# Second scores ahead of the weights' turning, spread row work, and idle matmuls at three places

**Trace summary.** The page is one execution under the profiler, slowest core; times in us unless marked ns, Lnnn a source line. Parts: engine busy times, 40 slices in busy tenths (PEclk is TensorE's granted clock), DMA queues, the critical chain, the costliest instruction groups (busy, mean ns, idle before and its releaser), DMA issues.

```text
span 523.4 us, 11050 instructions
## 1 busy us (share of the span) xinstructions
PE 484.4 (93%) x3381; PEld 433.9 (83%) x3382; DVE 294.6 (56%) x685; ACT 223.7 (43%) x613; POOL 207.6 (40%) x304
## 2 busy tenths in 40 slices
PE   2699999999989989999999999999789999999995
PEld 1578888888778889999999999998679898989884
DVE  0477988888852463422212222121599998998754
ACT  1148778677651113122221222210367665666631
POOL 4468778778620042222222222211242343432222
PEclk9999999999995699999999999999999999999999
DMA  7999704108051165665565655631400000000001
GB/s 187 272 322 311 239 10 154 49 10 262 20 193 37 56 211 195 208 190 178 205 214 207 200 171 200 217 106 39 160 2 2 11 10 20 11 20 21 11 22 40
DMA packets 50810, 65.35 MB, mean 125 GB/s; under 512 B 4926, under 2 KB 42298, under 8 KB 50778
## 3 DMA queue, kind: packets, MB, share of 16 engines
q1 hardware_dynamic: 44954, 56.09, 34.2%
q0 software_dynamic: 2416, 6.43, 3.5%
q10 hardware_dynamic: 3408, 2.44, 1.4%
HBM read 57.73 MB, written 7.21 MB: 124 GB/s over the span
## 4 chain that ended last, share of the span: by engine, by line
PE 76%; DVE 9%; issue 6%; ACT 3%; SPq 2%; DMA 2%; POOL 1%; DVEq 0%; ACTq 0%; POOLq 0%
PE o_ps L708 15%; PE o_ps L526 11%; PE score_ps L697 8%; PE pt_ps L697 8%; PE pt_ps L510 6%; PE in_ps L487 6%; PE out_ps L606 5%; PE score_ps L568 4%; PE out_ps L541 2%; PE out_ps L591 2%; DVE mx_sb L1185 2%; PE score_ps L564 2%; DVE s_sb L1194 1%; DMA gb<-n_L_ffn_expert_bias_dram 1%; PE in_ps L683 1%
## 5 line engine op out<-in xcount | busy, mean ns | idle before, releaser
L708 PE MATMUL o_ps<-wide,hT 128*128 x368 | 83.3, 379 | 0.7 <-DVE ys_sb L1363 0.7
L526 PEld LDWEIGHTS o_ps<-vblk,pt_sb 124*128 124x128 f32 x640 | 79.6, 194 | 4.6 <-ACT pt_sb L741 3.2
L526 PE MATMUL o_ps<-vblk,pt_sb 124*128 124x51 f32 x640 | 79.4, 271 | 1.8 <-ACT pt_sb L741 1.7
L708 PEld LDWEIGHTS o_ps<-wide,hT 128*128 128x128 f32 x368 | 68.1, 190 | 9.4 <-issue 1.1
L741 ACT ACTIVATE pt_sb<-pt_ps 124x640 f32<-124x640 f32 x64 | 44.9, 701 | 36.5 <-PE pt_ps L510 36.1
L899 POOL DMA_INDIRECT expert_y<-ys_sb,row_u x23 | 23.3, 1012 | 82.2 <-DVE ys_sb L1363 82.2
L907 POOL TENSOR_TENSOR po_ve<-po_mv,power 128x1 f32<-128x1 f32 x32 | 7.1, 221 | 108.0 <-DVE po_mv L1254 108.0
L510 PE MATMUL pt_ps<-cst,s_sb 128*124 128x128 f32 x320 | 46.8, 278 | 0.5 <-ACT pt_sb L741 0.3
L941 POOL TENSOR_TENSOR wide<-wide,rt_sb 128x616 f32<-128x616 f32 (+1 forms) x32 | 44.7, 1399 | 3.1 <-DMA wide<-in_fside_Bx16xSxS_dram 3.1
L697 PEld LDWEIGHTS score_ps<-xnT_sb,w_sb 128*128 128x128 f32 x384 | 44.7, 192 | 1.4 <-ACT xnT_sb L741 0.8
L697 PE MATMUL score_ps<-xnT_sb,w_sb 128*128 128x128 f32 x384 | 44.9, 275 | 0.6 <-ACT xnT_sb L741 0.6
(11 more groups left out here) (174 smaller groups left out, 856.7 us busy)
## 6 DMA issues: line engine op xcount, KB each, us to landing
w_sb<-in_L_ffn_w_dram SPq DMA_DIRECT2D x23, 1024.0 KB, 4.8
wide<-in_fside_Bx16xSxS_dram SPq DMA_DIRECT2D x8, 1232.0 KB, 12.0
wide<-in_L_ffn_w_dram SPq DMA_DIRECT2D x8, 1024.0 KB, 7.0
w_sb<-expert_y SPq DMA_DIRECT2D x8, 256.0 KB, 4.5
out_dram<-x_sb SPq DMA_DIRECT2D x16, 128.0 KB, 1.9
b2t_sb<-in_L_ffn_b_dram SPq DMA_DIRECT2D x12, 128.0 KB, 2.9
b2s_sb<-in_L_ffn_b_dram SPq DMA_DIRECT2D x11, 128.0 KB, 2.9
x_sb<-in_x_dram SPq DMA_DIRECT2D x4, 256.0 KB, 9.0
```

Of the source, the lines that this page charges most:

```text
L526: t = nc.tensor.matmul(o_ps[:, b, at:at + WH * HV], pt_sb[0:TW, kv % 2, w * P:(w + 1) * P], vblk[0:TW, b, w, c, :, :].rearrange("p h e -> ...
L708: i = nc.tensor.matmul(o_ps[:, 0, 0:D], hT_sb[parity][:, f, :], w2_sb[:, bass.ds(e * (FC * D) + f * D, D)], start=(f == 0), stop=(f == FC ...
```

**Starting point.**

| what | value |
|---|---|
| time before, median of 3 (lowest to highest) | 522.25 us (520.59 to 522.64) |
| profiled execution: its time, its span | 525.29 us, 523.4 us |
| TensorE busy | 484.4 us, 93% |
| VectorE, ScalarE, GpSimd busy | 294.6, 223.7, 207.6 us |
| first attention's steady steps, about 40 to 150 us | TensorE 97 to 100% busy in each 10 us |
| 0 to 10, 10 to 20, 20 to 30 us | TensorE busy 1.09, 5.39, 7.95 us |
| granted TensorE clock, 150 to 160, 160 to 170, 170 to 180 us | 0.72, 0.50, 0.58 |
| granted TensorE clock over the span | 0.977 |

**Task.**

```python
# layer 0: bias and causal mask; layer 1: neither
scores = einsum('bhqd,bhkd->bhqk', q, k) / 4 + attn_bias
attn = softmax(where(causal | padding, -inf, scores))
x = x + tanh(g_xattn[l]) * (attn_v(attn, v) @ wo + bo)      # q from layernorm(x)
# layer 0
top = argmax(layernorm(x) @ gate_w.T + gate_b + expert_bias)
x = x + tanh(g_ffn[0]) * (relu(xn @ w1[top] + b1[top]) @ w2[top] + b2[top])
# layer 1
x = x + tanh(g_ffn[1]) * (real(ifft(fft(xn) @ w)) + bias)
```

**Modification.**

- SyncE: the first half of the first bias pair and the small gate constants are issued ahead of wv and wo; the second half stays behind them.
- TensorE: 28 matmuls of zeros (`keep_warm_blank`) before the constants have come; 3 and 5 idle matmuls around the keys' projection; the gate's weights and b1 are turned inside the attention, after the second tile's transposes; wv and wo are turned in step 1, after its scores, and the values are prepared in steps 2 and 3.
- Both tails: idle matmuls begin at step 33 where they began at 36, and are spread otherwise; 6 in place of 8 follow the first attention.
- ScalarE, GpSimd, VectorE: tanh of the gates, the copies of the small weights and of wv and wo move into step 1; adding the output bias to a tile moves to a later step, one tile a step; the work on empty rows is split off to step 4; one of two products that make `hi_hot` goes from GpSimd to VectorE.
- The turned context has a buffer of its own, and `kb_sb` lies in `oT_sb`.

```diff
@@ SyncE
             load_x(0, 0, 2)
-            load_raw(2)
-            load_raw(3)
+            load_bias(0, (0,))
             sp.dma_start(b1_raw, ...).then_inc(small_in, 16)
...
-            load_bias(0)
+            load_raw(2)
+            load_raw(3)
+            load_bias(0, (1,))
             load_x(1, 2, 4)
@@ TensorE, attend(l)
                 transpose_x(1, 1)
                 if l == 0:
+                    pe.wait_ge(small_in, 16 * 4)
+                    for c in range(DC):
+                        nc.tensor.transpose(pt_ps[:, 1, c * NE:(c + 1) * NE], gw_raw[:, c * P:(c + 1) * P],
+                                            ident[0:NE, 0:NE])
+                    nc.tensor.transpose(pt_ps[:, 1, DC * NE:DC * NE + NE * FC], b1_raw,
+                                        ident[0:NE * FC, 0:NE * FC]).then_inc(sm_done, 1)
                     pe.wait_ge(s["kbd_ready"], QH)
@@ TensorE, step(j, k)
-                    late = isinstance(j, int) and 4 * j + k > UNITS + LAG_V
+                    late = isinstance(j, int) and 4 * j + k > UNITS
...
-                    if l == 0 and isinstance(j, int) and 4 * j + k == 0:
+                    if l == 0 and isinstance(j, int) and 4 * j + k == 1:
                         turn_weights(2, 4)
-                    if l == 0 and isinstance(j, int) and 4 * j + k in (1, 2):
+                    if l == 0 and isinstance(j, int) and 4 * j + k in (2, 3):
                         pe.wait_ge(wT_ev, 3)
-                        prepare_values(0, 4 * j + k - 1)
+                        prepare_values(0, 4 * j + k - 2)
                     if tail:
+                        if 4 * j + k in (UNITS + 1, UNITS + 2):
+                            keep_warm(score_ps[:, 0, :], 3)
                         weigh(j, k)
...
-                            if late:
-                                keep_warm(score_ps[:, 0, :], 4)
+                            if isinstance(j, int) and 4 * j + k == UNITS + 4:
+                                keep_warm(score_ps[:, 0, :], 2)
                             pe.wait_ge(s["on_done"], m + 1)
...
                         post(j, k, tail)
+                        if isinstance(j, int) and 4 * j + k in (UNITS + 4, UNITS + 6):
+                            keep_warm(score_ps[:, 0, :], (4 * j + k - UNITS) // 2 - 1)
...
-                            if late:
+                            if isinstance(j, int) and 4 * j + k in (UNITS + 3, UNITS + 5, UNITS + 7):
                                 keep_warm(score_ps[:, 0, :], 3)
@@ TensorE, main
+            def keep_warm_blank(n):
+                for i in range(n):
+                    nc.tensor.matmul(score_ps[:, 0, 0:P], on_sb[:, 0, 0:P], on_sb[:, 0, P:2 * P], start=True, stop=True)
+            pe.wait_ge(warm_ready, 1)
+            keep_warm_blank(28)
             pe.wait_ge(cst_in, 16)
             turn_weights(0, 2)
             turn_context(0)
+            keep_warm(o_ps[:, 0, :], 3)
             project_keys(0)
-            pe.wait_ge(small_in, 16 * 4)
-            for c in range(DC):
-                nc.tensor.transpose(pt_ps[:, 1, c * NE:(c + 1) * NE], gw_raw[:, c * P:(c + 1) * P],
...
+            keep_warm(o_ps[:, 0, :], 5)
             attend(0)
-            keep_warm(score_ps[:, 0, :], 8)
+            keep_warm(score_ps[:, 0, :], 6)
@@ ScalarE, attend(l)
                 keep_xT(0)
                 keep_q(0, 0)
-                if l == 0:
-                    keep_weights(2, 4)
-                    act.wait_ge(row_in, 16 * 5)
-                    nc.scalar.activation(tg[:, :], tg[:, :], ACT.Tanh).then_inc(tg_ready, 1)
...
+                    if l == 0 and isinstance(j, int) and 4 * j + k == 1:
...
+                        keep_weights(2, 4)
@@ GpSimd, routing
-            nc.gpsimd.tensor_scalar(hi_hot[:, :, 1, :], one, cst[:, C_TOKEN:C_TOKEN + 1], None, ALU.mult
-                                    ).then_inc(high_made, 1)
@@ VectorE, routing
+            dve.wait_ge(one_made, 1)
+            nc.vector.tensor_scalar(hi_hot[:, :, 1, :], one, cst[:, C_TOKEN:C_TOKEN + 1], None, ALU.mult
+                                    ).then_inc(hots_made, 1)
```

More of the change, by code:

```diff
@@ L90, in flamingo_kernel @@
         pt_sb = sb("pt_sb", [P, 2, NW * P])
+        ctx_t_sb = sb("ctx_t_sb", [P, DC * B * (CTX_COPIES) * KEYS])
         xn_sb = sb("xn_sb", [P, B, D])
@@ L155, in flamingo_kernel @@
         flat = s_sb[:, :, :].rearrange("p a c -> p (a c)")
-        ptf = pt_sb[:, :, :].rearrange("p a c -> p (a c)")
+        ctxf = ctx_t_sb[:, :]
         ctx_at = 4 * UP - B * D
@@ L160, in flamingo_kernel @@
         gw_raw = flat[0:NE, ctx_at - 256:ctx_at]
-        ctxT = ptf[:, 0:DC * B * CTX_COPIES * KEYS].rearrange("p (cb n) -> p cb n", cb=DC * B)
-        kb_at = DC * B * CTX_COPIES * KEYS
-        kb_sb = ptf[:, kb_at:kb_at + DC * B * KEYS].rearrange("p (c n) -> p c n", c=DC)
+        ctxT = ctxf[:, 0:DC * B * CTX_COPIES * KEYS].rearrange("p (cb n) -> p cb n", cb=DC * B)
+        kb_sb = oT_sb[:, :, :, :].rearrange("p b c t -> p (b c t)")[:, 0:DC * B * KEYS].rearrange("p (c n) -> p c n", c=DC)
         arT, aiT = wfr, wfi
@@ L194, in flamingo_kernel @@
         l1w_in, l1q_in, dft_in, ctx1_in = [sem(n) for n in ("l1w_in", "l1q_in", "dft_in", "ctx1_in")]
-        tg_ready, rows_ready = sem("tg_ready"), sem("rows_ready")
+        warm_ready, rows_ready = sem("warm_ready"), sem("rows_ready")
         flags_made = sem("flags_made")
@@ L293, in load_raw, with load_bias @@
                 sp.dma_start(raw[i], W["kqvo"[i]].rearrange("(c p) n -> p c n", c=DC)).then_inc(raw_in[i], 16)
-            def load_bias(i):
-                for b in range(B):
+            def load_bias(i, batches=range(B)):
+                for b in batches:
                     at = i * PAIR + b * HEADS * 2 * KEYS
@@ L551, in step @@
                         pe.wait_ge(wT_ev, 4)
-                        pe.wait_ge(sm_ev, 2)
+                        pe.wait_ge(sm_ev, 3)
                     if l == 1 and isinstance(j, int) and 4 * j + k == 0:
@@ L642, in _ @@
             turn_context(0)
+            keep_warm(o_ps[:, 0, :], 3)
             project_keys(0)
-            pe.wait_ge(small_in, 16 * 4)
-            for c in range(DC):
-                nc.tensor.transpose(pt_ps[:, 1, c * NE:(c + 1) * NE], gw_raw[:, c * P:(c + 1) * P],
-                                    ident[0:NE, 0:NE])
-            nc.tensor.transpose(pt_ps[:, 1, DC * NE:DC * NE + NE * FC], b1_raw,
-                                ident[0:NE * FC, 0:NE * FC]).then_inc(sm_done, 1)
+            keep_warm(o_ps[:, 0, :], 5)
             attend(0)
-            keep_warm(score_ps[:, 0, :], 8)
+            keep_warm(score_ps[:, 0, :], 6)
             pe.wait_ge(hots_made, 1)
@@ L665, in _ @@
                 if t == 0:
-                    pe.wait_ge(high_made, 2)
+                    pe.wait_ge(high_made, 1)
                 if t % 4 == 0:
-                    pe.wait_ge(hots_made, 1 + t // 4 + 1)
+                    pe.wait_ge(hots_made, 2 + t // 4 + 1)
                 i = nc.tensor.matmul(o_ps[:, 1, 2 * P:2 * P + 2 * MT], lo_hot[:, t, :],
@@ L765, in attend @@
                 keep_q(0, 0)
-                if l == 0:
-                    keep_weights(2, 4)
-                    act.wait_ge(row_in, 16 * 5)
-                    nc.scalar.activation(tg[:, :], tg[:, :], ACT.Tanh).then_inc(tg_ready, 1)
-                    act.wait_ge(sm_done, 1)
-                    copy(gwT[:, :, :].rearrange("p c e -> p (c e)"), pt_ps[:, 1, 0:DC * NE], sm_ev)
-                    copy(b1T[:, :], pt_ps[:, 1, DC * NE:DC * NE + NE * FC], sm_ev)
                 def step(j, k):
@@ L799, in step @@
                         nc.scalar.activation(s_sb[:, kk, 0:n], s_sb[:, kk, 0:n], ACT.Exp).then_inc(s["exp_done"], 1)
+                    if l == 0 and isinstance(j, int) and 4 * j + k == 1:
+                        act.wait_ge(row_in, 16 * 5)
+                        nc.scalar.activation(tg[:, :], tg[:, :], ACT.Tanh).then_inc(sm_ev, 1)
+                        act.wait_ge(sm_done, 1)
+                        copy(gwT[:, :, :].rearrange("p c e -> p (c e)"), pt_ps[:, 1, 0:DC * NE], sm_ev)
+                        copy(b1T[:, :], pt_ps[:, 1, DC * NE:DC * NE + NE * FC], sm_ev)
+                        keep_weights(2, 4)
                     if l == 1 and k % 2 == 0 and tile_on(j, 2 * j + k // 2 + 1):
@@ L915, in _ @@
             nc.gpsimd.memset(power[:, 1:2], EPS).then_inc(power_ready, 1)
+            nc.gpsimd.memset(on_sb[:, 0, :], 0.0).then_inc(warm_ready, 1)
             pool.dma_start(tg[:, 0:4:2], bcast(a["g_xattn"]), allow_slow_non_contiguous=True).then_inc(row_in, 16)
@@ L965, in step @@
                             rstd_in(s, m, (k // 2 + 1) % 2)
[L966 to L969, removed]
                     if k % 2 == 1:
-                        m, b = 2 * j + (k - 1) // 2 + 2, k // 2
+                        if isinstance(j, int) and 4 * j + k == 3:
+                            pool.wait_ge(rows_ready, 3)
```

(14 more changed lines are left out.)

**Outcome.** Change in run time: -1.3%.

| | before | changed |
|---|---|---|
| median of six runs each (lowest to highest) | 522.51 us (520.59 to 525.04) | 516.40 us (513.80 to 516.72) |
| ratio, with its 95% interval | | 0.987 [0.9838, 0.9903] |
| profiled execution: its time, its span | 525.29 us, 523.4 us | 516.31 us, 514.5 us |
| granted TensorE clock over the span | 0.977 | 0.989 |
| TensorE busy | 484.4 us | 485.9 us |

The kernel is 6.1 us faster in the median, 1.2% (the ratio goes by means).

A forecast was written before the change was run, and what follows sets the result against it. The prediction took TensorE to be busy without a gap in the steady attention, so an earlier start carries to the end. 522.25 - 5.5 (start) - 4.5 (held clock) - 0.5 (product) gave about 511.7 us, between 505 and 519.

The forecast's parts named there:

- a held clock: Behind the first attention: idle matmuls keep TensorE's granted clock up, worth 6 to 8 us; 6 in 10, taken as 4.5 us.
- the routing's first product: Behind the first attention: idle matmuls stop standing in the routing's way; counted within the 6 to 8 us there.
- the start: Up to the third scores: reordering and a warm TensorE give 5.5 us in all, carried through to the end.
- The first links: Gate constants' wait put behind the first projection, about 1.4 us; with second scores ahead of weights' copies, some 4 us.
- the warm start: Four short stages before the second scores: 2 to 3 us more if 28 idle matmuls bring TensorE up and it holds.
- the old start at half speed until about 33 us: Start of the kernel before: TensorE runs at half speed until about 33 us, though the view writes 1.00.
- The product moved from GpSimd to VectorE: In the routing: VectorE takes the product that costs GpSimd 2.10 us; worth about 0.5 us.
- The last attention's end: End of the last attention: stays level, with no gain or loss.

**Why the prediction was right in direction and too large in size.**

**The main cause of the outcome is the clock behind the first attention.** The kernel before with nothing but the new idle matmuls there took 518.30 us, against 523.49 us of the kernel before beside it on the same chip; the changed kernel without any idle matmul there took 520.82 us, against 514.90 us with them. The granted clock of each run sorts the times in the same way: of the kernel before on that first chip seven runs had 0.996 or more and took 516.05 to 519.89 us, fourteen had 0.984 or less and took 523.11 to 530.72; with the new idle matmuls alone all twelve had 0.992 or more. Of the twelve runs without any, the only one at 0.993 took 514.83 us. The profiles show how: the granted clock fell to 0.50 in that tail in the kernel before (154.5 to 178.4 us), with the old idle matmuls in the changed kernel (150.7 to 167.8 in one execution, 163.4 to 170.2 in another) and without any (151.6 to 178.9); in all five profiles of kernels with the new places it held at 1.00. Six idle matmuls added to the kernel before, in the two waits for ScalarE ahead of the weighing, also held it up to the last gate logits; so many as the 26 of the change may not be needed, which four runs do not settle. At half speed an output projection takes 2.09 us in place of 1.13, and the way from the last scores to the last gate logits 29.1 us in place of 22.1.

The prediction had this as its second largest term: it put a held clock at 6 to 8 us, gave it 6 chances in 10 and so took 4.5 us. The mechanism was right, and the size nearly: 5.2 us in the medians; between the two profiled executions 7.1 us up to the last gate logits, and 8.1 with the routing's first product behind them, which the prediction had counted in. The Trainium skill says, on the page "TensorE: Matmul & The Clock Gate", in Part 1, that the half clock is the default and that sustained activity lifts it. The trace agrees in part: with the waits filled the clock stayed at 1.00, but in the kernel before it stayed at 0.50 from 155 to 170 us with TensorE 85 to 99% busy in each 5 us.

**The step that failed is the start, put at 5.5 us: 2.6 us were measured.** The first links came as forecast: the wait for the gate's constants went behind the first projection, the second query projection no longer waited behind ScalarE's copies of the weights, and the second scores began at 23.87 us in place of 29.97. But the prediction took the lead at the second scores for the lead of the whole attention. The preparations of the values, which had stood ahead of the third and the fourth scores, were only put off to ahead of the fourth and the fifth; and the copies of the weights then made TensorE wait 1.87 us ahead of the third scores. At the first turning of an attention output the lead was 2.6 us, and the same at the last scores. Over more executions, three with the old start turn that output first at 48.2, 47.4 and 45.8 us, five with the new one at 45.6, 44.8, 44.3, 44.8 and 45.4: about 2.2 us between the means.

**Within it, the warm start of 2 to 3 us had a condition, and the condition failed.** The prediction said: if the idle matmuls bring TensorE up to speed and it holds. They brought it up (a query projection of 1.16 us in place of 2.08), but in five of six profiled executions with them the clock fell again between 18 and 30 us. In three of these, the changed kernel's first profile among them, it fell at the first preparation of the values, which then took 3.85 to 4.03 us in place of 2.40; from the third scores to the first turned output it was 17.9 us, and 16.2 in the four executions in which that preparation ran at full speed. So this fall costs 1.6 us. From the first query projection to that output it is 25.5 us in the one execution of the changed kernel where the clock held, 27.2 where it fell at the preparation, and 26.9 with the idle matmuls of the start left out: by these single executions a warm start is worth 1.4 us where it holds and nothing where it does not. In the time, without these idle matmuls the kernel took 516.73 us in four runs, against 516.40 with them in six and 514.90 in twelve, on other chips, so that a gain of up to some 2 us in the median is not excluded. Eight more idle matmuls in TensorE's wait ahead of the third scores gave 515.15 us and turned the first output no earlier, in an execution whose clock had fallen already before; whether they could hold it stays open. A smaller misreading went with this step: the prediction had the old start at half speed until about 33 us, but the preparation at 31.30 us took 2.53 us, against 2.40 at full speed, so it had ended by about then.

**One profile was taken for the kernel.** The profiled execution of before took 525.29 us, with a median of 522.25 us beside it, and its long fall of the clock does not occur in every run: over 23 runs on one chip the kernel before took 514.56 to 529.02 us, and the changed one 513.30 to 516.62 in twelve. So the change takes away most of a scatter, and its gain in the median depends on the chip and the runs: 6.1 us in the first six of each, 8.4 us in this larger set, against 10.5 us in the forecast's sum. Where the clock happens to hold in the kernel before, about the start's lead is left: its three runs on that chip with a granted clock of 0.996 or more took 514.56, 517.60 and 517.69 us, beside the changed kernel's median of 514.90.

**Small terms.** The product moved from GpSimd to VectorE was put at 0.5 us; from the comparison's end to the first gather 0.17 us were gained; on VectorE the product took 1.07 us, ahead of that engine's own comparisons. The routing's first product on TensorE came 1.03 us sooner behind the last logits, as the prediction had it: in the kernel before it stood behind eight idle matmuls at half speed. The last attention's end was to stay level: it lost 0.7 us, in all seven profiles with its new idle matmuls, as these came to stand in the chain (0.67 us ahead of a weighing, ten records in place of six ahead of the last transposes). And 1.2 us went at the second attention's start, where the clock fell for 3.4 us in the profiled execution of the changed kernel and not in that of before. Of eight profiles of kernels with a larger part of the change, seven fall there, and the second one of the changed kernel does not; of the two without, the kernel before and the one with six idle matmuls added, neither does. So it is not excluded that the change makes this fall more likely; it was not tried.

**What to carry to other kernels.**

Where the work thins out ahead of a serial stage, look at the granted clock there, and fill the waits with idle matmuls that end before the real work is ready: 20 of them held the clock over a tail of 22 us and were, with the six behind it, worth 5 us, and six in its first two waits may do; the same kind in the chain of another tail cost 0.7 us. Measure the lead of a reordered start not at the step that was pulled ahead but where both orders have done the same work. And take enough runs, and look at the granted clock of each, before a part is called worthless: four that lay within 1.0 us of each other on one chip (median 517.16 us) stood against twelve of the same kernel on another that reached from 517.19 to 525.55.

**What the runs showed of the hardware.**

The clock's falls are not tied to the work alone. With the same instructions on TensorE in the tail, it fell at 150.7 us in one execution of the changed kernel with the old idle matmuls and at 163.4 us in another, 8.0 and 21.2 us behind the start of the last scores. The falls lasted from 3.4 us (the kernel before with six idle matmuls added) to 23.9 us (the kernel before) and 27.3 us (the changed kernel without idle matmuls in that tail). Once it had fallen, a TensorE that was 85 to 99% busy at half speed for 15 us, from 155 to 170 us in the kernel before, did not bring it back. It had fallen there with no longer wait of TensorE than 0.80 us in the 8 us ahead of it.

The falls make a good part of the scatter of 14 us on one core, but not all of it: at the same granted clock over the span, 0.977, nine runs of the kernel before on one chip took 523.11 to 530.72 us. What else differs between them is not shown.

The Trainium skill, on the page "TensorE: Matmul & The Clock Gate", in Part 1, calls the warm-up at the start run-variable. The traces agree: with the same instructions at the start, the second query projection took 2.08 us in the kernel before and 1.16 in the one with only the new idle matmuls of the tail. The Trainium skill also says there that for modelling the ramp costs under 1% of a typical kernel's span. No run here measures that ramp by itself; a fall in the middle comes on top of it. Here, worked out from the medians, the tail's clock alone is 5.2 of 523.5 us, 1.0%, and the scatter of the kernel before on one chip 14.5 of 523.3 us, 2.8%.

Why the fall comes in one execution and not in another was not tried, and stays open.
